# Projection of a decoder layer: order of heads and features in the columns of q and k, and the pair in which x is loaded

**Trace summary.** How to read it: one execution, slowest core, us unless ns; L and a number is a source line. 1 busy time by engine, 2 the same in 40 slices (tenths; PEclk the granted TensorE clock), 3 DMA queues, 4 the chain that set the end, 5 groups by cost and what they waited for, 6 DMA issues and landing times. The chain is left out here.

```text
span 2687.1 us, 35293 instructions
## 1 busy us (share of the span) xinstructions
PE 2436.7 (91%) x13050; PEld 1945.0 (72%) x13065; DVE 1620.3 (60%) x2673; ACT 1187.2 (44%) x2287; POOL 883.1 (33%) x930
## 2 busy tenths in 40 slices
PE   7788778878769999999999979999989999999797
PEld 6576566757658887887888867888867878888543
DVE  4332222223268989888888877644445555565698
ACT  2111111011059999999999972100133222221298
POOL 0111111111136666666666642111110101010297
PEclk9899898889979999999999989999988999999899
DMA  6223322333234444444444445443321222212265
GB/s 203 94 75 98 99 92 77 102 101 94 79 102 118 116 103 120 112 110 111 118 114 107 105 116 194 174 164 127 124 86 63 75 83 75 83 63 79 105 224 205
DMA packets 234378, 301.67 MB, mean 112 GB/s; under 512 B 13536, under 2 KB 154848, under 8 KB 234208
## 3 DMA queue, kind: packets, MB, share of 16 engines
q1 hardware_dynamic: 234208, 299.42, 35.4%
HBM read 165.15 MB, written 117.44 MB: 105 GB/s over the span
## 5 line engine op out<-in xcount | busy, mean ns | idle before, releaser
L808 POOL TENSOR_SCALAR prob<-prob,factor 128x640 f32<-128x640 f32 (+7 forms) x512 | 376.1, 747 | 297.7 <-DVE factor L787 297.6
L781 DVE TENSOR_REDUCE neg_max<-ps_s 128x1 f32<-128x640 f32 (+7 forms) x512 | 386.3, 754 | 92.6 <-PE ps_s L714 86.2
L711 PE MATMUL ps_s<-kT,qT 128*128 128x512 f32 (+2 forms) x1536 | 384.0, 361 | 38.2 <-PEq L180 33.8
L755 ACT ACTIVATE prob<-ps_s,neg_max 128x640 f32<-128x640 f32 (+7 forms) x512 | 382.1, 747 | 54.1 <-DVE neg_max L781 47.9
L791 DVE TENSOR_TENSOR pT_lo<-ps_t,pT_hi 128x512 fp32r<-128x512 f32 x576 | 382.4, 680 | 4.3 <-ACT pT_hi L762 3.4
L762 ACT ACTIVATE pT_hi<-ps_t 128x512 fp32r<-128x512 f32 x576 | 337.1, 601 | 14.3 <-PE ps_t L723 10.6
L711 PEld LDWEIGHTS ps_s<-kT,qT 128*128 128x128 f32 x1536 | 270.1, 190 | 98.3 <-issue 44.8
L723 PE MATMUL ps_t<-ident_r,prob_words 128*128 128x128 f32 x2304 | 270.8, 248 | 1.1 <-DVE pT_lo L791 0.2
L513 POOL TENSOR_TENSOR product<-product 128x512 f32<-128x512 f32 x40 | 51.5, 1289 | 640.9 <-DVE product L469 640.9
L736 PE MATMUL ps_o<-pT_hi,v_sb 128*128 128x512 f32 x576 | 259.4, 450 | 1.2 <-ACT y_both L767 0.9
L360 PE MATMUL ps_w<-xT_hi,w_qkv_hi 128*128 128x512 f32 x768 | 255.8, 416 | 0.7 <-DVE w_qkv_lo L448 0.7
(11 more groups left out here) (167 smaller groups left out, 4142.2 us busy)
## 6 DMA issues: line engine op xcount, KB each, us to landing
qT_all<-split SPq DMA_DIRECT2D x128, 256.0 KB
qT<-qT_all SPq DMA_DIRECT2D x128, 256.0 KB, 3.1
x_in<-x SPq DMA_DIRECT2D x64, 512.0 KB, 3.3
x_in<-in_x SPq DMA_DIRECT2D x64, 256.0 KB, 5.3
kT<-kT_all SPq DMA_DIRECT2D x32, 512.0 KB, 7.0
y_low<-y_both SPq DMA_DIRECT2D x128, 128.0 KB, 2.2
yT<-y_sb SPq DMA_DIRECT2D x128, 128.0 KB, 2.9
x_res<-in_x SPq DMA_DIRECT2D x32, 512.0 KB, 3.5
```

Source lines behind the costliest of these rows:

```text
L711: nc.tensor.matmul(out[:, first:first + wide], qT[:, v % Q_RING, h, :], kT[group % 2][:, part, first:first + wide], start=(part == 0), sto ...
L755: nc.scalar.activation(probabilities(prob, n), ps_s[n % S_RING][:, 0:width(n)].rearrange("p (j k) -> p j k", k=P), ACT.Exp, bias=neg_max[: ...
L781: nc.vector.tensor_reduce(neg_max[:, n % ROWS:n % ROWS + 1], ps_s[n % S_RING][:, 0:width(n)], axis=AX.X, op=ALU.max, negate=True).then_inc ...
L808: nc.gpsimd.tensor_scalar(row, row, factor[:, n % ROWS:n % ROWS + 1], 1.0, ALU.mult, ALU.mult).then_inc(p_normed, 1)
```

**Starting point.**

| what | value |
|---|---|
| median time | 2689.57 us |
| profiled execution, its own time | 2688.87 us |
| its span | 2687.1 us |
| TensorE matmul busy | 2436.7 us (91%) |
| VectorE, ScalarE, GpSimd busy | 1620.3, 1187.2, 883.1 us |
| mean granted clock of TensorE | 0.946 of full speed |
| last matmuls of the projection | about 723 us from the start |
| idle time of TensorE ahead of the first scores of attention | 33.8 us |
| a matmul of 128x512 in the projection (L360), median in a stretch of two and a half pairs | 0.389 us, overlapping the next |

**Task.**

```python
# B = 4, T = D = 1024, 16 query heads, 4 key and value heads, 64 features a head (DH); all float32
q = (x @ Wq).reshape(b, t, H, DH)
k = (x @ Wk).reshape(b, t, HKV, DH)
v = (x @ Wv).reshape(b, t, HKV, DH)
q = _apply_rope(q, sin, cos, half)     # halves x1, x2 -> x1*cos - x2*sin, x1*sin + x2*cos
k = _apply_rope(k, sin, cos, half)
att = softmax(causal(q @ k^T / sqrt(DH)))
x = _layernorm(x + (att @ v) @ Wo)
x = _layernorm(x + cross_attention(x, ctx_1024))
x = _layernorm(x + fp8_feed_forward(x))
```

**Change tried.** The columns of the weights and the rows of the tables are put in the order (feature, head) within a half, where they were (head, feature). The destination of a store of q or k is walked in the same order: features outermost, then heads, then time; what lies where in `qT_all` and `kT_all` stays the same. SyncE loads x of block n+1 in pair 0 of block n, where it did so in pair 1. The semaphore of the loads of k becomes two, one for each parity of the group.

```diff
-        self.k_loaded = sem("k_loaded")
+        self.k_loaded = [sem(f"k_loaded{i}") for i in range(2)]
...
-                         kT[group * P:(group + 1) * P, :].rearrange("(s d) t -> d s t", d=DH)).then_inc(self.k_loaded, 16)
+                         kT[group * P:(group + 1) * P, :].rearrange("(s d) t -> d s t", d=DH)).then_inc(self.k_loaded[group % 2], 16)
...
                 for e in range(2):
-                    dst = heads.rearrange("(x s e f) t -> s e x f t", s=2, e=2, f=HALF)[s, e, first:first + GROUP, :, cols]
+                    dst = heads.rearrange("(x s e f) t -> s e f x t", s=2, e=2, f=HALF)[s, e, :, first:first + GROUP, cols]
                     sp.dma_start(dst, split[:, e, s, :].bitcast(F32)).then_inc(stored, 16)
...
-                    if pair == 1 and n + 1 < NB:
+                    if pair == 0 and n + 1 < NB:
                         load_x(n + 1, 0)
                         load_x(n + 1, 1)
...
-                        pe.wait_ge(k_loaded, (group + 1) * 32)
+                        pe.wait_ge(k_loaded[group % 2], (group // 2 + 1) * 32)
...
-    angle = np.tile(angle, (P // HALF, 1))
+    angle = np.repeat(angle, P // HALF, axis=0)
...
-    halves = lambda w: w.reshape(D, -1, GROUP, 2, HALF).transpose(1, 0, 3, 2, 4).reshape(-1, D, 2 * P)
+    halves = lambda w: w.reshape(D, -1, GROUP, 2, HALF).transpose(1, 0, 3, 4, 2).reshape(-1, D, 2 * P)
```

**Outcome.** Change in run time: -6.6%.

The kernel took 2511.51 us (median of 4 runs, 2509.92 to 2512.32), against 2688.91 us before: a ratio of 0.9339, 95% interval 0.9323 to 0.9355.

| | before | after | gone |
|---|---|---|---|
| TensorE's waits for x (L337, after: L338) | 74.2 us | 11.5 us | 62.7 us |
| TensorE's waits for the low part of x | 56.4 us | 0.9 us | 55.5 us |
| last matmul of the projection (start of the scores less the gap) | 723.2 us | 570.8 us | 152.4 us |
| of that, not explained by the two rows of waits | | | 34.2 us |
| gap ahead of the scores of attention | 33.8 us | 9.6 us | 24.2 us |

A forecast was written before the change was run, and what follows sets the result against it. The prediction took TensorE and the stores of q and k to bound the projection. Gains of 126 + 31 + 22 less 5 make 174 us off the 2688.91 us before, for 2516 us, range 2498 to 2545.

The forecast's parts named there:

- strongest doubt: Stores of q and k: scattered 2 KB rows set the rate, block stays some 92 us, 2700 to 2760 us; slower 0.02.
- What bounds the projection: Projection: TensorE, 10.9 us a pair, and stores of q and k on four engines, 12 to 17 us a pair.
- The rate after: Stores of q and k, 32 features outermost: all engines share one, about 196 GB/s, 5 to 6 us a pair.
- The waits: TensorE in the projection: some 126 of 130.6 us of waits go, 14 stalls, two in each of seven blocks.
- The clock: TensorE behind every stall: low clock costs some 2.2 us each, 31 us in all, which goes.
- The gap before attention: Idle 33.8 us before attention: mostly backlog of stores; about 10 to 12 us needed, so 22 us go.
- 5 us given back in the first block: First block: loads of weights and x now meet there, costing 5 us.
- Attention keeps its time: Attention: it reads the same layout and should keep its time.
- The earlier load of x: Projection: x is requested a pair earlier, and its stall of 10 us goes as well.

**Why the prediction was right, and where its terms were off.**

The forecast was 2516 us, within 2498 to 2545 us; the kernel took 2511.51 us.

**The main cause.** The outermost dimension of the stores of q and k went from 4 heads to 32 features, so all the DMA engines share a store instead of four: the DMA share reaches 0.9 in slices with stores, where it lay at 0.25. A pair's 1 MB had gone out at 102 GB/s, and since there is one `split` buffer, ScalarE's splits came 15.0 us apart, while TensorE needs 10.9 us for a pair. This held TensorE back through two waits in each of seven blocks and in the drain at the end. The new store order alone, with x still loaded in the second pair, took 2516.13 us (ratio to before 0.936, interval 0.934 to 0.938), against 2511.51 us for the full change (0.934, 0.932 to 0.936) and 2688.91 us before. The number of engines was moved both ways with the old columns and the old addresses kept. With each store cut into one DMA for each head, 32 features outermost, the kernel took 2559.68 us with a DMA busy share of 0.5 to 0.6. With DMAs of two heads it took 3102.24 us, at 51 GB/s and a share of 0.13, against 102 GB/s and 0.25 for four heads. These two are single runs, but their 129 and 413 us are far outside the 2 to 5 us by which four runs of one kernel spread. The forecast's strongest doubt, that the scattered rows of 2 KB set the rate and not the engines, falls with them: the rows and their addresses stayed, and the rate rose or halved.

The Trainium skill states this rule in "DMA: Bandwidth & Descriptors", section "Why a DMA increments its semaphore by 16 and not by 1": a DMA is spread over the largest number of engines, at most 16, that divides the slowest dimension of both its access patterns. The traces agree on outermost sizes of 2 (51 GB/s), 4 (102 GB/s) and 32 (up to 385 GB/s in a slice). By the same section a DMA that SyncE issues takes the lowest-numbered engines. The 51 GB/s of several small DMAs in flight together fits that all of them landed on the same two.

**What bounds the projection.** The forecast named the stores and the four engines, which was right. Its rate for them, 60 to 90 GB/s and so 12 to 17 us a pair, was an average over stretches in which the engines also rested. While storing they moved 102 GB/s, about 10 us for the 1 MB. The rest of the 15.0 us is the 1.1 us from the start of a split to the issue of the first store, and the start and the end of the transfer: its first three slices of 1.1 us moved only 11, 31 and 47 GB/s. It is a serial loop of one buffer, and not a full queue. So a stretch average understated the rate, and it was luck that it bracketed the loop.

**The rate after.** The forecast took 196 GB/s, from a stretch in which x was loaded, and 5 to 6 us a pair. It was some 5 us, with slices up to 385 GB/s and rests of about 6 us between pairs. As either is below 10.9 us, nothing hung on it.

**The waits: 126 us forecast, 118.2 us measured.** This is the term that was too large. TensorE lost 130.6 us to waits for x and for its low part. The forecast counted 14 waits, two in each of seven blocks, and gave them 126 us. In the trace before, those 14 come to 119.4 us. The other two are at the very start: the first load of x, which holds TensorE for 10.3 us before and 10.4 us after, and 0.9 us of waiting for the low part. 12.4 us of waits remained after the change: these two and 1.1 us in the first block.

**The clock: 31 us forecast, 34.2 us measured.** Behind each wait the granted clock was low: before, groups of two matmuls started 0.85 us apart behind a wait of 8 to 10 us, at a granted clock of 0.50 (the lower of its two levels, 1.2 GHz), where they start 0.45 us apart at 1.00 (2.4 GHz). With the waits gone TensorE's busy time fell by 34.4 us for the same 13050 matmuls. A wait therefore cost its length and nearly three tenths more (34.2 on 118.2 us).

**The gap before attention: 22 us forecast, 24.2 us measured.** Before, the last matmul of the projection was at 723.2 us, but ScalarE's last splits came at 736.92 and 751.99 us, each behind stores. After, the last split was at 576.01 us, 5 us behind the last matmul, and the gap is 9.6 us.

**5 us given back in the first block: none.** There x meets the loads of weights, but TensorE's wait for x fell from 4.0 to 1.1 us. With the new store order and the old place of the load it stayed at 4.1 us, so the place of the request made the difference and not the traffic. This is the one part of the earlier load that the traces show: about 3 us.

**Attention keeps its time.** It does; the first scores came 176.6 us earlier and the whole span is 176.6 us shorter. The second semaphore for the loads of k was not run alone, but it is no rival for the gain: with the single one kept and one DMA for each head, the gap before attention fell to 14.2 us too.

**The earlier load of x.** The forecast counted the waits for x as won by the store and the load together, without saying by which. With the load alone moved the kernel took 2646.06 us (ratio 0.984, interval 0.982 to 0.985): 43 us. With the store order in place the load brought 4.6 us of medians, not clear of the intervals. So the two parts do not add up: the late x had been a product of the slow stores, and moving the request only shortened one step in six of the stores' loop, from 16.3 us to 10.0 us or less. A block's splits took 85.8 us in place of 92.6 us, which over seven blocks is the gain of 43 us, within a few us. While that loop set the pace, 36.4 of the 63.6 us of waits for x that went came back as waits for the low part of x.

The sum of the forecast, 126 + 31 + 22 - 5 = 174 us, against 118.2 + 34.2 + 24.2 = 176.6 us: the term too large by 8 us and those too small by 10 us cancelled.

**What to carry to other kernels.**

If the DMA share sits flat at 4 or 2 sixteenths (0.25 and 0.13 here) while an engine waits for stores, look at the outermost dimension of the destination and of the source before moving requests around. Lay out the columns on chip, by permuting weights ahead of time, so that one DMA has a large outermost dimension. Cutting the store into DMAs that each have it works as well, but only while the issue of them is hidden: with 16 DMAs a pair, issued in 8.84 us, the kernel took 44 us longer than with the new columns and x loaded in the same place (2559.68 against 2516.13 us). A wait that names a load may be the last in a line: the queue that issues the load was itself held up, and there moving the load alone gave a quarter of what freeing the queue did.

**What the runs showed of the hardware.**

- The rate of these stores of 2 KB rows goes with the engines at work: 51 GB/s on two and 102 GB/s on four, 25.5 GB/s for each, flat over many slices. How many engines work is taken from the DMA share, 0.13 and 0.25.
- Small DMAs in flight together that each have an outermost size of two moved 51 GB/s between them, half of what those with an outermost size of four did; they did not spread over more engines.
- Issuing a DMA took SyncE a median 0.51 us (256 KB, four heads), 0.59 us (256 KB, 32 features outermost), 0.84 us (128 KB, two heads) or 0.43 us (64 KB, one head); 16 of the last took 8.84 us. The stores on all engines then moved about 140 GB/s, where 4 DMAs of 256 KB reached 300 GB/s and more in single slices.
- TensorE ran the projection at a mean granted clock of 1.00 (0 to 570.8 us) once its waits were gone, and at 0.90 before (0 to 723.2 us), where a stretch that held a wait of 10 us was granted 0.64.
